# Output scaling one iteration later on ScalarE, and a reordered set-up with two load counts

**Trace summary.** The page is one execution under the profiler, slowest core; times in us unless marked ns, Lnnn a source line. Parts: engine busy times, 40 slices in busy tenths (PEclk is TensorE's granted clock), DMA queues, the critical chain, the costliest instruction groups (busy, mean ns, idle before and its releaser), DMA issues. The chain is left out here.

```text
span 2912.0 us, 60950 instructions
## 1 busy us (share of the span) xinstructions
PE 2591.8 (89%) x19420; PEld 2312.2 (79%) x19420; DVE 2162.2 (74%) x5313; ACT 1440.2 (49%) x3197; POOL 1300.4 (45%) x1954
## 2 busy tenths in 40 slices
PE   2799999999999999999999999999999985999970
PEld 2688888888888888888888888888888874877760
DVE  3577777777777777777777777777777655777765
ACT  0355555555555555555555555555555532556544
POOL 2534444444444444444444444444444432666665
PEclk8799999999999999999999999999999987999985
DMA  6744444444444444444444444444445304778758
GB/s 217 250 172 155 149 147 150 146 145 145 145 145 145 145 145 145 145 145 145 145 145 145 145 145 145 147 147 148 149 151 180 111 8 161 268 268 268 266 191 346
DMA packets 158413, 484.78 MB, mean 166 GB/s; under 512 B 24224, under 2 KB 63648, under 8 KB 154016
## 3 DMA queue, kind: packets, MB, share of 16 engines
q1 hardware_dynamic: 129744, 438.11, 43.4%
q0 software_dynamic: 13248, 36.72, 3.3%
q10 hardware_dynamic: 15344, 9.00, 1.0%
HBM read 428.69 MB, written 110.76 MB: 185 GB/s over the span
## 5 line engine op out<-in xcount | busy, mean ns | idle before, releaser
L725 ACT ACTIVATE score_weights_or_pooled<-bank 128x512 f32<-128x512 f32 x448 | 352.9, 832 | 440.3 <-PE bank L535 392.2
L505 PE MATMUL bank<-score_weights_or_pooled,x_image 128*128 128x64 f32 x4096 | 513.6, 270 | 0.0
L505 PEld LDWEIGHTS bank<-score_weights_or_pooled,x_image 128*128 128x128 f32 x4096 | 499.1, 193 | 0.0
L535 PEld LDWEIGHTS bank<-attn_spread,x_turned 128*128 128x128 f32 x4096 | 478.5, 194 | 15.2 <-issue 8.6
L535 PE MATMUL bank<-attn_spread,x_turned 128*128 128x64 f32 x4096 | 482.9, 276 | 0.3 <-POOL attn_spread L1339 0.3
L1031 DVE BATCH_NORM_STATS2 bn_pixels<-x_turned 128x6 f32<-128x256 f32 x1024 | 379.9, 416 | 125.4 <-ACT x_turned L725 111.3
L725 ACT ACTIVATE x_turned<-bank 128x512 f32<-128x512 f32 x512 | 305.4, 597 | 300.3 <-PE bank L494 300.1
L928 DVE TENSOR_REDUCE feats<-feats_pixels 128x64 f32<-128x1024 f32 x248 | 300.5, 1212 | 118.0 <-DMA feats_pixels<-in_x 118.0
L494 PE MATMUL bank<-ident,x_image 128*128 128x128 f32 x2048 | 312.7, 276 | 4.4 <-DVE score_weights_or_pooled L1025 1.9
L838 ACT ACTIVATE attn_exp<-bank,minus_max 128x256 f32<-128x256 f32 x512 | 237.7, 471 | 127.0 <-DVE minus_max L1095 126.9
L494 PEld LDWEIGHTS bank<-ident,x_image 128*128 128x128 f32 x2048 | 252.6, 145 | 46.9 <-issue 15.6
(11 more groups left out here) (265 smaller groups left out, 5253.3 us busy)
## 6 DMA issues: line engine op xcount, KB each, us to landing
x_image<-in_x SPq DMA_DIRECT2D x128, 1024.0 KB, 8.1
feats_pixels<-in_x SPq DMA_DIRECT2D x248, 512.0 KB, 4.2
layer_weights<-expert_weights_split SPq DMA_DIRECT2D x111, 512.0 KB, 6.2
rows_by_expert<-spare_rows SPq DMA_DIRECT2D x206, 264.0 KB, 5.0
rows<-rows_by_expert SPq DMA_DIRECT2D x37, 528.0 KB, 6.9
sums<-expert_sums SPq DMA_DIRECT2D x8, 2048.0 KB, 23.3
expert_weights_split<-q_masked SPq DMA_DIRECT2D x18, 512.0 KB, 3.2
out_dram<-sums ACTq DMA_DIRECT2D x8, 1024.0 KB, 5.6
```

The costliest lines, as they stand in the source:

```text
L505: last = mm(banks[2 + q % 2][:, (g % GPQ) * SH:(g % GPQ + 1) * SH], pixels(c, g), G[:, c, g * LPG:(g + 1) * LPG, :], start=(c == 0), stop= ...
L535: last = mm(banks[i % 2][:, (g % GPQ) * SH:(g % GPQ + 1) * SH], XT[:, g, c * P:(c + 1) * P], A[:, g, :, :], start=True, stop=True)
L725: return act.activation(out, in_, ACT.Copy)
```

**Old kernel.**

| | before |
|---|---|
| time, median of 3 runs | 2921.87 us |
| profiled execution: time / span | 2914.03 us / 2912.0 us |
| TensorE matmul busy | 2591.8 us (89%) |
| VectorE busy | 2162.2 us (74%) |
| ScalarE busy | 1440.2 us (49%) |
| GpSimd busy | 1300.4 us (45%) |
| TensorE busy in 0 to 40, 40 to 80, 80 to 120, 120 to 160 us | 7.3, 14.4, 25.9, 37.6 us |
| TensorE busy in 2500 to 2600, 2600 to 2700 us | 91.8, 91.2 us |
| DMA in 2500 to 2600, 2600 to 2700 us | 268, 271 GB/s |

**Task.**

```python
h = tokenizer(x)                       # x: (32, 256, 64, 64); stride 4: 256 tokens of 16 pixels
h = layernorm(h + attention(h))        # 8 heads
# experts
expert_logits = softmax(relu(h @ router_w1 + router_b1) @ router_w2 + router_b2)
top_w, top_i = top_k(expert_logits, 2)
routing_weights = softmax(top_w)
h1 = relu(h @ expert_w1 + expert_b1)   # for each of 6 experts
h2 = relu(h1 @ expert_w2 + expert_b2)
expert_out = h2 @ expert_w3 + expert_b3
combined = sum(expert_out[top_i] * routing_weights)
h = layernorm(h + combined)
```

**Patch.** In the expert stage ScalarE scales the output of tile i-3 instead of i-2 in iteration i, and does it ahead of the high copies of layer 2 (of tile i-1) instead of behind them; the loop has one more iteration. In set-up, the loads that only the router and the experts need (router weights and biases, hidden biases, expert_before) count on a semaphore of their own, late_loads, which is waited for just before setup_done. VectorE sums the first two quarters of image 0 ahead of the wait for the set-up loads, and the other two behind its folding work. SyncE loads feats steps 0 and 1 of image 1 without waiting, and moves the expert weights through before it loads steps 2 and 3, and all the rest before steps 4 to 7. VectorE sums steps 0 and 1 ahead of image 0, and steps 2 to 7 inside its pair loop, at pairs 1, 2, 3, 4, 6 and 7, instead of six steps ahead of the loop and two at pairs 6 and 7.

```diff
--- before.py
+++ after.py
@@ -108,7 +108,7 @@
         def sem(name):
             return whole.enter_context(nc.semaphore(name))
 
-        setup_loads = sem("setup_loads")
+        setup_loads, late_loads = sem("setup_loads"), sem("late_loads")
         raw_loaded = [sem(f"raw_weight_loaded{i}") for i in range(RAW_SLOTS)]
         weight_split, split_stored = sem("weight_split"), [sem(f"split_stored{i}") for i in range(2)]
         spare_built, spare_stored, tail_filled, filled = sem("spare_built"), sem("spare_stored"), sem("last_rows_filled"), sem("rows_filled")
@@ -315,12 +315,15 @@
                     (raw_wq, halves_of(wq_t)), (raw_wk, halves_of(wkv[0:C, :])), (raw_wv, halves_of(wkv[C:2 * C, :])),
                     (raw_wqkv, halves_of(wqkv_t)), (PW[:, :, :], halves_of(proj_t)), (WG[:, :, :], halves_of(wgate_t)),
                     (WF[:, :, :], halves_of(wfinal_t)), (ident[:, :], ident_in),
-                    (sel_q, sel_in[:, 0]), (sel_k, sel_in[:, 1]), (RW1[:, :, :], halves_of(rw1)),
+                    (sel_q, sel_in[:, 0]), (sel_k, sel_in[:, 1]),
                 ]
                 for dst, src in setup:
                     sp.dma_start(dst, src).then_inc(setup_loads, 16)
                 for q in range(QUARTERS):
                     load_quarter(0, q)
+                sp.dma_start(RW1[:, :, :], halves_of(rw1)).then_inc(late_loads, 16)
+                for k in range(2):
+                    sp.dma_start(XF[:, k, :], x_img[1, :, k % CH, k // CH * QP:(k // CH + 1) * QP]).then_inc(feats_loaded[k], 16)
                 for i in range(RAW_SLOTS):
                     load_raw(i)
                 sp.wait_ge(spare_built, 3)
@@ -332,13 +335,10 @@
                         if i + RAW_SLOTS < 3 * E6:
                             load_raw(i + RAW_SLOTS)
 
-                load_feats(0, 1, range(0, 2))
                 move_splits(range(0, SPLITS))
                 load_feats(0, 1, range(2, 4))
-                move_splits(range(SPLITS, SPLITS + 4))
-                load_feats(0, 1, range(4, 6))
-                move_splits(range(SPLITS + 4, 3 * E6))
-                load_feats(0, 1, range(6, FEATS))
+                move_splits(range(SPLITS, 3 * E6))
+                load_feats(0, 1, range(4, FEATS))
                 load_quarter(1, 0)
                 load_quarter(1, 1)
                 load_feats(0, 2, range(0, 2))
@@ -377,7 +377,7 @@
                 sp.wait_ge(split_stored[0], 16 * 9)
                 sp.wait_ge(split_stored[1], 16 * 9)
 
-            SETUP_LOADS = 16 * (16 + 4 + len(VECS) + 1 + 2 * CH)
+            SETUP_LOADS, LATE_LOADS = 16 * (10 + 6 + len(VECS)), 16 * (1 + 3 + 1 + 2 * CH)
 
 
             @block.tensor
@@ -728,6 +728,8 @@
                     (row_w, vecs[KVW, :].partition_broadcast(P)), (row_b, vecs[KVB, :].partition_broadcast(P)),
                     (pixmask[:, :], masks_in[:, 0:SH]), (headmask[:, :], masks_in[:, SH:SH + HPC]),
                     (pb_raw, vecs[PB, :].partition_broadcast(P)), (bf_row[:, :], vecs[BFINAL, :].partition_broadcast(P)),
+                ]
+                late = [
                     (RW2[:, :], rw2), (RB2[:, :], rb2.partition_broadcast(P)),
                     (before[:, :, :], masks_in[:, SH + HPC:SH + HPC + E6 * E6].rearrange("p (a b) -> p a b", a=E6)),
                 ]
@@ -737,12 +739,14 @@
                                       allow_slow_non_contiguous=True).then_inc(setup_loads, 16)
                     for dst, src in setup:
                         act.dma_start(dst, src).then_inc(setup_loads, 16)
+                    for dst, src in late:
+                        act.dma_start(dst, src).then_inc(late_loads, 16)
                     act.dma_start(RB1[:, :], rb1.rearrange("(p o) -> p o", o=1),
-                                  allow_slow_non_contiguous=True).then_inc(setup_loads, 16)
+                                  allow_slow_non_contiguous=True).then_inc(late_loads, 16)
                     for n, b in enumerate((eb1, eb2)):
                         for m in range(CH):
                             act.dma_start(B12[:, n * CH + m, :], b[:, m * P:(m + 1) * P].rearrange("e p -> p e"),
-                                          allow_slow_non_contiguous=True).then_inc(setup_loads, 16)
+                                          allow_slow_non_contiguous=True).then_inc(late_loads, 16)
                 act.wait_ge(setup_done, 1)
 
                 def take_r(t):
@@ -928,6 +932,14 @@
                         dve.tensor_reduce(R[:, k % CH, k // CH * LPQ:(k // CH + 1) * LPQ], XF[:, k % 2, :].rearrange(
                             "p (l n) -> p l n", n=N2), AX.X, ALU.add).then_inc(feats_summed, 1)
 
+                def sum_first(quarters):
+                    for q in quarters:
+                        dve.wait_ge(x_loaded[q], 16)
+                        for c in range(CH):
+                            dve.tensor_reduce(R[:, c, q * LPQ:(q + 1) * LPQ], X[:, c, q * QP:(q + 1) * QP].rearrange(
+                                "p (l n) -> p l n", n=N2), AX.X, ALU.add).then_inc(feats_summed, 1)
+
+                sum_first(range(0, 2))
                 dve.wait_ge(setup_loads, SETUP_LOADS)
                 dve.wait_ge(su_v, 4)
 
@@ -970,12 +982,8 @@
                 for c in range(CH):
                     dve.tensor_scalar(WQ[:, c, :], raw_wq[:, c, :], vcol[:, QW, c:c + 1], None, ALU.mult).then_inc(su_v, 1)
                     dve.tensor_scalar(WA[:, c, :], raw_wqkv[:, c, :], vcol[:, GAMMA, c:c + 1], None, ALU.mult).then_inc(su_v, 1)
+                sum_first(range(2, QUARTERS))
                 SU_P = 2 * CH + 4 * CH + 2 * CH + 2 * HEADS + CH * CH
-                for q in range(QUARTERS):
-                    dve.wait_ge(x_loaded[q], 16)
-                    for c in range(CH):
-                        dve.tensor_reduce(R[:, c, q * LPQ:(q + 1) * LPQ], X[:, c, q * QP:(q + 1) * QP].rearrange(
-                            "p (l n) -> p l n", n=N2), AX.X, ALU.add).then_inc(feats_summed, 1)
                 dve.wait_ge(su_p, SU_P)
                 dve.tensor_copy(bq_col[:, :], banks[0][:, 0:CH]).then_inc(su_v, 1)
                 dve.tensor_scalar(aq_bias[:, :], banks[1][:, 0:CH], float(D) ** -0.5, None, ALU.mult).then_inc(su_v, 1)
@@ -989,6 +997,7 @@
                 dve.tensor_copy(WV[:, :, :], halved(4)).then_inc(su_v, 1)
                 n += 1
                 dve.wait_ge(su_v, n)
+                dve.wait_ge(late_loads, LATE_LOADS)
                 dve.nop().then_inc(setup_done, 1)
 
                 ostep = Steps(dve, route_chain, ROUTE_LINKS)
@@ -1187,7 +1196,7 @@
                     dve.wait_ge(prefix_taken, at(r, 1, 1))
                     ostep.finish()
 
-                def image(t, a, r, more=True, after=True):
+                def image(t, a, r, more=True, after=True, in_loop=(6, 7)):
                     T, B, ROUTE = t is not None, a is not None, r is not None
                     if T: tstep.start(t)
                     if B: astep.start(a)
@@ -1208,7 +1217,9 @@
                         if T:
                             pixel_stats(t, p)
                             if p == 14: take_probs(t, 0)
-                            if more and p in (6, 7): sum_feats(t + 1, range(p, p + 1))
+                            if more and p in in_loop:
+                                k = FEATS - len(in_loop) + in_loop.index(p)
+                                sum_feats(t + 1, range(k, k + 1))
                         if B:
                             if p == 9: take_v(a)
                             if p == 11: scale_v(a, 0)
@@ -1250,14 +1261,11 @@
 
                 stats_r(0)
                 norm_q(0)
-                sum_feats(1, range(0, 3))
+                sum_feats(1, range(0, 2))
                 q_low(0)
-                sum_feats(1, range(3, 4))
                 take_qs(0, 1)
-                sum_feats(1, range(4, 5))
                 take_qs(0, 3)
-                sum_feats(1, range(5, 6))
-                image(0, None, None)
+                image(0, None, None, in_loop=(1, 2, 3, 4, 6, 7))
                 image(1, 0, None)
                 with dve.Fori(2, NB - 2) as t:
                     image(t, t - 1, t - 2)
@@ -1604,11 +1612,11 @@
 
                 act.wait_ge(tables_ready, 3)
                 rows_high(0)
-                for i in range(TILES + 2):
+                for i in range(TILES + 3):
                     if i < TILES: hidden1(i)
                     if i + 1 < TILES: rows_high(i + 1)
+                    if 0 <= i - 3 < TILES: scale_y(i - 3)
                     if 0 <= i - 1 < TILES: hidden2_high(i - 1)
-                    if 0 <= i - 2 < TILES: scale_y(i - 2)
 
             @block.vector
             def _(dve):
```

**Effect.** Run time stayed within half a per cent, down by 0.36%.

| | before | with the change |
|---|---|---|
| median | 2923.31 us (20 runs, 2909.91 to 2937.94) | 2912.36 us (20 runs, 2895.97 to 2931.37) |
| profiled execution: time / span | 2914.03 / 2912.0 us | 2913.70 / 2911.6 us |
| first to last turning of rows in the expert stage | 2437.2 to 2797.5: 360.3 us | 2435.9 to 2801.3: 365.4 us |
| rstd_attn of image 0 | 157.8 us | 154.7 us |
| last feats_turned (image 31) | 2267.8 us | 2264.9 us |

The ratio is 0.9964, 95% interval 0.9947 to 0.9982: 0.36% faster, some 11 us, where 49 were forecast. The measured time lies outside the forecast range of 2856 to 2892 us.

The account below looks back on a forecast made before the run. The prediction took a ScalarE, VectorE, ScalarE circle of 10.36 us a tile as the expert stage's bound, TensorE after the change. 2921.9 less 31 (expert stage) less 18 (set-up) gave 2873 us, 8 in 10 between 2856 and 2892.

Parts of the forecast that it names:

- Step 1: Expert stage: TensorE's 0.88 us gap before layer 1 comes from a circle ScalarE, VectorE, ScalarE with period 10.36 us.
- Step 2: Expert stage: with the scaling moved, TensorE becomes the limit; 0.86 us a tile over 37 tiles, taken as 31 us saved.
- Step 3: Expert stage: DMA rises from 268 to about 290 GB/s, below 390, and VectorE's 8.4 us of work fit.
- Step 4: Set-up: first work 8 us earlier, image 0's pixels some 30 us, less about 10 us stall for feats 4; 18 us kept.
- The way to the other side: Image 0, expert stage: feats waits give back set-up, tile stays 10.4 us: 2925 us; chance within 0.5% 0.03.

**Why the prediction was wrong.**

**What moved the time.** The kernel was forecast at 2873 us (49 faster) and ran at 2912 (11 faster). The 0.36% come from set-up: with its edits alone on the kernel before the ratio is 0.9959, with the whole change 0.9964. The later scaling of the output on ScalarE brings nothing; by itself it made the kernel slower by 0.40% (1.0015 to 1.0065). It took away TensorE's wait of 24.8 us ahead of layer 1, between 2500 and 2800 us, and put one of 25.6 us for loads of rows in its place.

**Step 1, what held TensorE ahead of layer 1: right in its rows, incomplete in its cause.** The prediction read a circle over ScalarE's scaling, VectorE and ScalarE with a period of 10.36 us against 9.47 us of TensorE (9.2 us, as the runs show in which it never waits), and took the place of the scaling for the lever. The circle is real, and the change opens it: the 24.8 us of waiting ahead of layer 1 between 2500 and 2800 us fell to none. But nearly 1 us of the 10.36 was an overlap that the prediction passed over: VectorE's two hidden_low subtractions took 1.19 us each (mean of 48) beside GpSimd's sum of rows and bias, against 0.69 us for hidden_low of the same shape at L1673. With that sum one iteration earlier, and the scaling left where it was, the two together took 1.34 us instead of 2.29, the circle's period was 9.40 us, and the kernel 1.2% faster.

**Step 2, "TensorE becomes the limit", 31 us: this is where it failed.** Behind the circle that it took away, the prediction looked only at VectorE's busy time (8.4 us a tile) and at the DMA rate, not at how far ahead of their use the loads run. There stands a path: turning of rows, copy on ScalarE, scaling, four stores and the sum on GpSimd, SyncE's bias and weight loads, the rows load, its landing, and the turning two tiles on. In before it took 12.3 us up to the issue and 6.9 us to land, 19.2 us for two tiles, and the load came 1.5 us ahead of need. By itself this would still have let a tile shrink from 10.36 to 9.6 us, some 28 us in 37 tiles. But the change made the path longer, and closed it to a circle. In before the scaling waited for y_biased and not for the turned rows; with the change it stands right behind the copy of the turned rows, for which ScalarE waited 15.0 us between 2500 and 2800 us and not at all in before. GpSimd's first store then starts 3.0 to 3.3 us after a turning instead of 2.8, and the sum 5.15 us after the first store instead of 4.80. Up to the issue it is 12.9 us with the change and 13.2 with the scaling alone (medians), and the loads land after 7.2 and 7.1 us (from 5.6 to 9.3): 10.0 to 10.2 us a tile before any late landing. The waiting went to the turning of rows. Measured, the term of 31 us is none in the whole change (2912 us with the scaling, 2912 us without) and minus 12 us on the kernel before. That the new wait is this order of work, and no limit of the DMA engines, is shown by the run that added only GpSimd's sums of rows and bias one iteration earlier, ahead of the stores, to the whole change: 2869.5 us, 302 GB/s instead of 261 to 273, TensorE never waiting. The stretch from the first to the last turning fell from 365.4 to 328.8 us there. The 31 us were there, but this edit couldn't reach them.

**Step 3, DMA at 290 GB/s is no limit, and VectorE's work fits: right.** 300 GB/s were moved as soon as the loads were let go. VectorE fits only just: in the run with the whole change and the earlier sums it was busy 98.2 of 100 us, as row_ids took 2.3 us a tile beside GpSimd's sum instead of 0.17. In before it was busy 78 of 100 us, 8.1 us a tile.

**Step 4, set-up, 18 us: right in mechanism, larger than measured.** It forecast the first work at about 24.4 us (26.05 measured), image 0's pixels 30 us earlier (24.0), and a stall of about 10 us for feats step 4 at pair 3 (9.25). With set-up's edits alone the kernel was 12 us faster, with an interval of 4 to 20 us: 18 is half as much again, and not excluded. The measured lead less the measured stall, 24.0 less 9.25, is 14.7 us, so most of the difference lies in the lead. What the forecast left out is TensorE's clock. In the profiled execution of the change the granted clock fell in the stall to the lower level, 1.2 GHz, and stayed there for 44.4 us; of 24 us of lead 3.0 were left. That was not typical: in two other profiled executions with the same set-up it was at the lower level for 17.1 and 10.2 us, and 9.2 and 8.7 us were left. With the sums of feats steps 4 to 7 at later pairs, so without the stall, 13.5 us were left at the same place. The Trainium skill, page "TensorE: Matmul & The Clock Gate", section "What's actually happening", says that the throttled state is the default and that activity releases it. By that rule the upper level was due while TensorE was busy 10.00 of 10.00 us from 110 us on; the clock stayed at the lower level until 139 us, and the measurement decides.

**The way to the other side.** The prediction's strongest argument against itself named the pieces (stall for feats, lead given back, tile at 10.4 us by delayed copies and scattered stores, 2925 us), and with the scaling alone the kernel did end slower than before, at 2934 us. It was given almost no weight: 0.03 for a time within 0.5% of before. How a store that starts later delays the loads of rows was not followed up.

**What stays open.** Single profiles of the same program part differ by up to 9 us. Image 31's feats_turned comes at 2267.8, 2271.3, 2275.2 and 2276.4 us in the four profiled executions with the old set-up, and at 2258.5, 2259.4 and 2264.9 us in the three with the new one. So the profile of before is the earliest of its kind and that of the change the latest of its kind, and the 2.9 us between them say little. The means are 12 us apart, which is what the times say of set-up. The one execution with the later pairs came at 2255.4 us, 5.5 us before the mean of the three, and the kernel's median was 6 us lower than with the change alone; neither is clear of the noise. Why the scaling costs 12 us by itself and nothing beside the new set-up isn't shown: with the intervals (1.0015 to 1.0065 alone; 0.9947 to 0.9982 with it and 0.9932 to 0.9986 without it beside the new set-up) one cost of some 5 us in both would agree, as the expert stage got 5 to 13 us longer in the profiles wherever the scaling was moved without the sums. Part of it may be the clock, which fell for short whiles behind the longer waits for rows.

**What to carry to other kernels.**

When a wait is taken out of a pipeline, look for the next circle before counting the gain: for each buffer that is loaded, take the time from issue to use, less the landing; a spare 1.5 us on a two-tile circle of 20 us is worth no more than 0.75 us a tile. Then ask whether the change makes that path itself longer: here it did, by 0.6 to 0.9 of the 1.5 us. An instruction that takes longer than its like elsewhere (1.19 us and 0.69 us here) in a circle that sets the pace is the first thing to explain; here it was an overlap with another engine, and moving that engine's work by one iteration brought three times what the change brought. And a stall in which TensorE starves can cost more than its length, as the granted clock falls with it; how much more differed from execution to execution.

**What the runs showed of the hardware.**

A VectorE instruction of 128x4 elements with two SBUF inputs took 2.1 to 2.9 us instead of 0.17 when a GpSimd tensor sum of 2.4 us ran beside it, and ended with it (2609.51 and 2609.47 us). This was so too where it started 0.23 us ahead of the sum (2557.89 and 2558.12 us, ends 2560.53 and 2560.50). The sum was no longer for it (2.38 us).

A VectorE instruction that read a PSUM bank took 0.74 us beside the same sum and 0.74 us without it.

TensorE's granted clock stayed at its lower level for 44.4 us although the engine was busy all through the last 29 of them; in two other kernels with the same set-up and the same stall it was there for 17.1 and 10.2 us.

Loads of rows landed in 6.9 to 7.3 us (medians) where SyncE issued bias, two weight loads and the rows load within 2.6 us, and in 5.8 to 5.9 us in the runs with the earlier sums, where these issues were spread over more than 5 us, although 300 GB/s were moved instead of 268.
